# A layer norm without its root, and transposes ahead of the third score unit, in an attention and expert kernel on eight cores

## The chip, the cores and the metric

The kernel runs on one Trainium2 chip, on all 8 cores of it at once. A core has TensorE (PE in the profile; its weight loads are PEld), VectorE (DVE), ScalarE (ACT), GpSimd (POOL) and SyncE (SP, which here only issues DMAs). The metric is the device time in microseconds of the slowest core, the median over the runs.

## The reference

The input `L0_attn_x` has 16 sequences of 512 tokens with 128 channels. Each sequence goes through a causal attention of 16 heads of 64 and a small mixture of experts, with layer norms around both:

```python
x = x + _layernorm(_L0_attn_ref(_layernorm(x), Wq, Wk, Wv, Wproj, q_rms_w, k_rms_w, omega, u))
x = x + _layernorm(_L0_ffn_ref(_layernorm(x), router_weight, e_bias, gate_w, ...))

def _layernorm(x, axis=-1, eps=1e-05):
    m = jnp.mean(x, axis=axis, keepdims=True)
    v = jnp.var(x, axis=axis, keepdims=True)
    return (x - m) / jnp.sqrt(v + eps)

# in _L0_attn_ref
q, k, v = ((x @ W).reshape(B, T, H, D) for W in (Wq, Wk, Wv))
q = _rmsnorm(q, q_rms_w)          # q / sqrt(mean(q*q) + 1e-5) * w, over the 64 channels of a head
k = _rmsnorm(k, k_rms_w)
gate = softplus(einsum('bthd,hd->bht', k, u_n) / sqrt(D))
bias = -dist * softplus(omega) * slopes * gate            # causal, else -inf
attn = softmax(q @ k.T / sqrt(D) + bias)
y = (attn @ v).reshape(B, T, H * D) @ Wproj
```

Queries and keys are normed over their head after the product. A factor that all channels of a token share (the root of the first layer norm) therefore leaves them but for the 1e-5: with c = x - mean and s = var + 1e-5, the root mean square of (c/sqrt(s)) W plus 1e-5 equals that of c W plus 1e-5 s, up to the factor s. The values keep the factor 1/sqrt(s).

## The kernel before, in words

A core has two sequences, t = 0 and t = 1. A prologue (t = -1 in the code) norms the first one, transposes it (`xT`), makes queries and keys of the first 8 heads (eight pieces `qk0`, split into a high and a low part, three matmuls each, L928 to L930), gate logits (`gl`) and values (`v0`). Then `iteration(t)` runs 8 slots m for each sequence, one for each pair of heads. I write slot (t, m).

A slot on TensorE is: score units 0 and 1 of pair m (L954 for query by key in three parts, L962 for the bias), attention by values of the two heads of the pair before (`pv`, L985, 40 pairs of small matmuls for each head), the pieces of `ahead_of_third_unit(t, m)`, score unit 2 (the last key blocks, narrower), and the pieces of `behind_third_unit(t, m)`. Which pieces a slot has is written by hand in `FIRST_SLOTS` and `SECOND_SLOTS`: `tq`, `tk` transpose queries and keys of the next pair (L935), `ty` transposes outputs y of an earlier pair (L993), `qk0`/`qk1`/`v0`/`v1` are products of the coming group of heads or sequence, `al` transposes the bias rows (L1024), `xT`/`xnT` a normed input, `gate`, `up`, `route`, `proj` and others belong to the experts. In before only `xT` and `xnT` (and `tq`, `tk` in slot (0,0)) stand ahead of the third unit.

All these pieces and the two `pv` take their PSUM bank from a ring of four, in the order of `ALL_PIECES`: `free_bank` lets TensorE begin a piece only when the piece four places earlier has been evacuated. In a slot whose pieces are pv, pv, tq, tk, ty, c1, c2, c3, c4, the transposes `ty` take the bank of the slot's first pv (free once VectorE has normalised that head, L1381 `y_pair`), c1 that of the second pv, c2 that of `tq` (free once ACT has rounded it to `q_hi`, L708, and DVE has taken the remainder `q_lo`, L1387), c3 that of `tk` (`k_hi` L713, `k_lo` L1394), c4 that of `ty` (ACT's `yT`, L736).

ACT takes in a slot the exps of the three units (L698, two each), the evacuations of the pieces, the squares and copies of the products (L760, L750) and roots. DVE takes in order: normalise two heads (L1376 reciprocal, L1381), then piece by piece `q_lo`, `k_lo`, the scaling of the pair after next (`scale_pair`, L1414), sums of squares (L1401 `ssq`), copies of values for t = 0 (L1624), and whatever else stands in `iteration(t)` (bias columns, L1455 to L1472, at the end of slot (0,2); weights of the routing, L1559 to L1573, behind the two normalises of slot (1,6)). POOL masks the probabilities (L585), and makes the root of the layer norm (L554 variance plus eps, L557 power -1/2).

At the start DVE takes statistics of the first sequence (L1269, L1272), the norm of `u` (L1300 to L1303), then the normed tiles (L1306, subtract and multiply, behind POOL's root), the low part of Wk (L1294 `split_w`), `unit_u` (L1320), the low part of the transposed input (L1609 `xT_lo`), the low part of Wq, `wqk` (L1314 `query_scale`, which needs the four small columns `wcol` of the norm weights), and then the sums of squares of the products (L1401). SP issues xin, Wk, constants, Wq, `wcol` four times, WkT, Wv, and the remaining weights.

## Time and profile before

| what | value |
|---|---|
| median of 2 runs | 253.74 us (253.35 to 254.13) |
| profiled execution, time | 253.79 us |
| its span on the slowest core, core 4 | 252.1 us (other cores 249.9 to 251.7) |
| granted TensorE clock, mean of a core | 0.991 to 0.997 of full |
| busy on core 4: PE, DVE, ACT, POOL | 226.3, 174.0, 142.0, 52.8 us |

The span runs from the first to the last instruction on the core, the time of the execution also has what lies around it, here 1.7 us. In rows of a timeline the columns are: start in us, duration in us, engine, line, operation, output <- inputs, shape, count, and in brackets the idle time of the engine just before the row with the instruction that ended it. DVE is busy for more than two thirds and TensorE for nine tenths: a short wait of the one for the other shows in brackets, slot by slot.

### The profile page before, as it was taken

How to read it: one execution, taken by the hardware profiler on the slowest of the kernel's cores; microseconds unless marked ns; L12 is line 12 of the kernel's file. 1: busy time of each engine (PE TensorE's matmuls, PEld its weight loads, DVE VectorE, ACT ScalarE, POOL GpSimd, SP SyncE). 2: the span in 40 equal slices, each digit the busy share in tenths (PEclk: the TensorE clock that was granted, in tenths of full speed). 3: DMA queues.
4: the chain of work that ended last, by engine and by line, in shares of the span. 5: the costliest groups of instructions: out<-in, count | busy, mean ns of one | idle time of the engine just before them, and what ended most of it. 6: DMA issues, size and time to landing. Idle time of an engine off the chain costs nothing.

```text
span 252.1 us, 6675 instructions; the slowest of 8 cores (249.9 to 252.1 us)
## 1 busy us (share of the span) xinstructions
PE 226.3 (90%) x2675; PEld 186.1 (74%) x2675; DVE 174.0 (69%) x494; ACT 142.0 (56%) x309; POOL 52.8 (21%) x114
## 2 busy tenths in 40 slices
PE   0398899989999999999999889999979999999892
PEld 0285678768778788687897677676767888998691
DVE  2769765968965958938608684787985468577943
ACT  3379597796687977667816855835363221425120
POOL 0650592032021120220201240202020212100142
PEclk9999799999999999999999999999999999999999
DMA  4797001000000000000000000000000000000011
GB/s 117 242 275 234 19 0 44 3 0 4 3 0 3 4 1 3 3 0 3 3 0 3 1 3 3 1 3 3 0 3 3 1 3 0 3 0 0 4 42 42
DMA packets 5550, 6.76 MB, mean 27 GB/s; under 512 B 1200, under 2 KB 3632, under 8 KB 5520
## 3 DMA queue, kind: packets, MB, share of 16 engines
q1 hardware_dynamic: 5168, 6.06, 8.3%
q8 instruction: 21, 0.34, 0.6%
q10 hardware_dynamic: 352, 0.28, 0.3%
q14 instruction: 9, 0.07, 0.1%
HBM read 5.82 MB, written 0.52 MB: 25 GB/s over the span
## 4 chain that ended last, share of the span: by engine, by line
PE 59%; DVE 21%; ACT 10%; issue 5%; POOL 2%; DMA 2%; POOLq 0%; DVEq 0%; ACTq 0%
PE ps_work L985 13%; PE ps_scores L954 13%; PE ps_work L928 6%; PE ps_work L929 4%; PE ps_work L930 4%; PE ps_scores L962 3%; PE ps_work L1126 3%; ACT probs L698 3%; DVE q_lo L1387 3%; PE ps_work L1066 3%; ACT q_hi L708 3%; DVE ssq L1401 2%; DVE qk L1414 2%; PE ps_work L1191 2%; DMA xin<-in_x 2%
## 5 line engine op out<-in xcount | busy, mean ns | idle before, releaser
L698 ACT ACTIVATE probs<-ps_scores 128x384 f32<-128x384 f32 (+1 forms) x96 | 43.4, 528 | 30.5 <-PE ps_scores L962 30.3
L585 POOL TENSOR_SCALAR_AFFINE_SELECT probs<-probs 128x384 f32<-128x384 f32 x64 | 24.9, 422 | 110.8 <-ACT probs L698 110.8
L985 PE MATMUL ps_work<-v,probs 128*64 128x66 f32 x1280 | 40.9, 223 | 0.0
L985 PEld LDWEIGHTS ps_work<-v,probs 128*64 128x64 f32 x1280 | 38.6, 138 | 2.7 <-issue 2.6
L954 PE MATMUL ps_scores<-q_lo,k_hi 64*128 64x256 f32 (+2 forms) x128 | 28.5, 441 | 0.5 <-ACT probs L698 0.5
L1387 DVE SCALAR_TENSOR_TENSOR q_lo<-ps_work,wqk,q_hi 128x512 fp32r<-128x512 f32 x16 | 12.0, 750 | 21.6 <-ACT q_hi L708 21.6
L928 PE MATMUL ps_work<-w_lo,xT_hi 128*128 128x512 f32 x48 | 22.9, 477 | 4.2 <-DVE q_lo L1387 2.7
L1401 DVE TENSOR_REDUCE ssq<-sq 128x8 f32<-128x512 f32 x32 | 21.0, 681 | 4.5 <-ACT sq L760 3.8
L760 ACT ACTIVATE sq<-ps_work 128x512 f32<-128x512 f32 x32 | 19.4, 607 | 5.3 <-DVE ssq L1401 3.6
L1414 DVE TENSOR_TENSOR qk<-qk,rms 128x512 f32<-128x512 f32 x32 | 21.4, 707 | 0.1
L954 PE MATMUL ps_scores<-q_hi,k_lo 64*128 64x256 f32 (+2 forms) x128 | 20.8, 320 | 0.0
L954 PE MATMUL ps_scores<-q_hi,k_hi 64*128 64x256 f32 (+2 forms) x128 | 20.8, 319 | 0.0
L929 PE MATMUL ps_work<-w_hi,xT_lo 128*128 128x512 f32 x48 | 20.1, 419 | 0.0
L962 PE MATMUL ps_scores<-alibi_queries,alibi_keys 64*128 64x512 bf16 (+3 forms) x128 | 20.0, 307 | 0.0
L930 PE MATMUL ps_work<-w_hi,xT_hi 128*128 128x512 f32 x48 | 19.8, 413 | 0.0
L935 PE MATMUL ps_work<-consts,qk 128*128 128x128 f32 x128 | 18.1, 284 | 1.6 <-DVE qk L1414 1.6
L750 ACT ACTIVATE qk<-ps_work 128x512 f32<-128x512 f32 x32 | 19.5, 610 | 0.0
L954 PEld LDWEIGHTS ps_scores<-q_lo,k_hi 64*128 64x128 f32 x128 | 12.4, 190 | 7.6 <-issue 5.8
L935 PEld LDWEIGHTS ps_work<-consts,qk 128*128 128x128 f32 x128 | 14.1, 144 | 3.9 <-issue 2.2
L928 PEld LDWEIGHTS ps_work<-w_lo,xT_hi 128*128 128x128 f32 x48 | 9.8, 204 | 9.6 <-DVE q_lo L1387 6.1
L1381 DVE TENSOR_TENSOR y_pair<-ps_work,rsum 128x256 f32<-128x256 f32 x32 | 13.6, 425 | 2.1
L928 PE MATMUL ps_work<-xnT_lo,gu_hi 128*128 128x512 f32 (+1 forms) x34 | 13.0, 383 | 1.9 <-DVE q_lo L1387 1.6
(212 smaller groups left out, 458.1 us busy)
## 6 DMA issues: line engine op xcount, KB each, us to landing
hT<-in_gate_up_T SPq DMA_DIRECT2D x3, 256.0 KB, 6.7
dn<-in_down_T SPq DMA_DIRECT2D x1, 576.0 KB, 9.4
xin<-in_x SPq DMA_DIRECT2D x2, 256.0 KB, 4.3
hT<-in_Wk SPq DMA_DIRECT2D x2, 256.0 KB, 6.8
hT<-in_Wq SPq DMA_DIRECT2D x2, 256.0 KB, 8.0
probs<-in_WkT SPq DMA_DIRECT2D x1, 512.0 KB, 7.6
hT<-in_Wv SPq DMA_DIRECT2D x2, 256.0 KB, 9.4
wp<-in_Wproj SPq DMA_DIRECT2D x1, 512.0 KB, 9.4
```

Source lines behind the costliest of these rows:

```text
L585: last = pool.affine_select(out=v, in_=v, compare_op=ALU.is_ge, fill=0.0, base=0, pattern=[[0, len(cols)], [1, P]], channel_multiplier=-1)
L698: act.activation(pr[2 * (m % 2) + b][:, c0:c0 + n], ps_s[(3 * m + k) % 2][b][:, skipped:skipped + n], ACT.Exp).then_inc(exp_ready, 1)
L928: pe.matmul(dst, lhs_hi, rhs_lo, start=True, stop=False)
L929: pe.matmul(dst, lhs_lo, rhs_hi, start=False, stop=False)
L930: return pe.matmul(dst, lhs_hi, rhs_hi, start=False, stop=True)
L935: last = pe.transpose(dst[:, n * P:(n + 1) * P], tok[:, n, 2 * m:2 * m + 2, :].rearrange("p h d -> p (h d)"), ident[:, :])
L954: pe.matmul(ps_s[n_unit % 2][b][:, c:c + n], lhs[half_of(b), keys], rhs[half_of(b), queries], start=lhs is kh and rhs is ql, stop=False)
L962: last.append(pe.matmul(ps_s[n_unit % 2][b][:, c + n - WIDTH[j]:c + n], alT[m // 4][half_of(b), keys], alQ[half_of(b), m % 4, T - WIDTH[j] ...
L985: last = pe.matmul(y[rows_, i * P:i * P + VW], pr[h % 4][:, at:at + P // 2], vg[g][:, j, c:c + VW], start=(j == 0), stop=(j == i))
L1387: dve.scalar_tensor_tensor(out=q_lo[m % 2][:, :], in0=bank(t, "tq", m)[:, :], scalar=wqk[:, 0:1], in1=q_hi[m % 2][:, :].bitcast(F32), op0= ...
L1401: dve.tensor_reduce(ssq[:, 1 - is_k(i), tile_of(i), :], sq[i % 2][:, :].rearrange("p (h d) -> p h d", d=D), AX_X, ALU.add).then_inc(ssq_re ...
L1414: dve.tensor_tensor(tokens, tokens, rms[:, g, :, 1 - is_q, in_group].unsqueeze(3).to_broadcast([P, NT, 2, D]), ALU.mult).then_inc(q_scaled ...
```

## The change

The change has four parts.

1. A table `TURNS_AHEAD` says how many of a slot's `xT`, `xnT`, `tq`, `tk`, `ty` go ahead of the third score unit. They stand first in the lists, so `tq` and `tk` go ahead in 15 slots of 16 (all but (1,7), which has none), and one `ty` in 12 of them: (0,2) to (0,7) and (1,1) to (1,6). Slot (0,0) had its two there before. On ACT `q_hi` and `k_hi` go ahead of the third unit's exps likewise; `yT` stays behind them. DVE's order in the slots doesn't change with the table.
2. The first layer norm only subtracts the mean (`centred`, one operation where two were, no wait for POOL's root). Variance plus 1e-5, times 1e-5, goes to `eps_rows`, which `mean_squares` adds in place of the constant. The values get POOL's root as a scale, in ACT's copy for t = 1 and in DVE's copy for t = 0; both wait for the root, which for the second sequence lies in a buffer of its own (`v_scale`).
3. On DVE at the start the norm of `u` and `unit_u` stand behind the centred tiles and the split of Wk.
4. On SP the constants go ahead of Wk, and WkT and Wv ahead of the four `wcol` columns.

```diff
+TURNS_AHEAD = {0: (2, 2, 3, 3, 4, 3, 3, 3), 1: (2, 3, 3, 3, 4, 3, 3, 0)}
 def ahead_of_third_unit(t, m):
-    kinds = ("tq", "tk") if (t, m) == (0, 0) else ("xT", "xnT")
-    return [p for p in others(t, m) if p[0] in kinds]
+    return [p for p in others(t, m) if p[0] in ("xT", "xnT", "tq", "tk", "ty")][:TURNS_AHEAD[t][m]]
...
+        v_scale = [ln_rs["ln1"], sb("v_scale1", [P, NT])]
+        eps_rows = sb("eps_rows", [P, NT, 1])
...
             sp.dma_start(xin[:, :, :], x_v[0]).then_inc(x_loaded, 16)
+            sp.dma_start(const[:, :], consts).then_inc(consts_in, 16)
             sp.dma_start(w_raw[:, w_cols("k", 0)], Wk[:, 0:BANK]).then_inc(w_loaded["k", 0], 16)
-            sp.dma_start(const[:, :], consts).then_inc(consts_in, 16)
             sp.dma_start(w_raw[:, w_cols("q", 0)], Wq[:, 0:BANK]).then_inc(w_loaded["q", 0], 16)
+            sp.dma_start(wkT, WkT).then_inc(wkT_in, 16)
+            sp.dma_start(w_raw[:, w_cols("v", 0)], Wv[:, 0:BANK]).then_inc(w_loaded["v", 0], 16)
             for dst, src in [
...
-            sp.dma_start(wkT, WkT).then_inc(wkT_in, 16)
-            sp.dma_start(w_raw[:, w_cols("v", 0)], Wv[:, 0:BANK]).then_inc(w_loaded["v", 0], 16)
...
                 if kind in ("v0", "v1") and t != 0:
+                    act.wait_ge(ln_rstd["ln1"], nth(t, off, 1, 0))
...
-                                   ACT.Copy).then_inc(v_ready, 1)
+                                   ACT.Copy, scale=v_scale[t + off][:, i:i + 1]).then_inc(v_ready, 1)
...
                             for kind, i in ahead_of_third_unit(t, m):
-                                piece(t, kind, i)
+                                if kind != "ty":
+                                    piece(t, kind, i)
...
+            def centred(t, off):
+                dve.wait_ge(ln_aggr["ln1"], nth(t, off, NT, NT - 1))
+                for i in range(NT):
+                    dve.tensor_scalar(normed[:, i, :], xin[:, i, :], ln_mv["ln1"][:, i, 0:1], None,
+                                      ALU.subtract).then_inc(centred_tile, 1)
+            def eps_of_rows(t, off):
+                dve.tensor_scalar(eps_rows[:, :, 0], ln_mv["ln1"][:, :, 1], EPS, EPS, ALU.add, ALU.mult).then_inc(eps_ready, 1)
...
-                dve.tensor_scalar(msq[:, :, :], ssq[:, is_q, :, :], 1.0 / D, EPS, ALU.mult, ALU.add).then_inc(msq_ready, 1)
+                dve.wait_ge(eps_ready, nth(t, off, 1, 0))
+                dve.scalar_tensor_tensor(out=msq[:, :, :], in0=ssq[:, is_q, :, :], scalar=1.0 / D,
+                                         in1=eps_rows[:, :, :].to_broadcast([P, NT, HG]), op0=ALU.mult,
+                                         op1=ALU.add).then_inc(msq_ready, 1)
...
-                    dve.tensor_copy(vg[g][:, i, 0:HG * VW].rearrange("p (h d) -> p h d", d=VW)[:, :, 0:D],
+                    dve.wait_ge(ln_rstd["ln1"], nth(t, off, 1, 0))
+                    dve.tensor_scalar(vg[g][:, i, 0:HG * VW].rearrange("p (h d) -> p h d", d=VW)[:, :, 0:D],
```

The first place where the order moves is the slot. On TensorE in slot (0,3) there stand before, from the second half of the third unit on (`qk` is the normed queries and keys whose transposes are `tq` and `tk`, `y_pair` the input of `ty`, `w_lo` by `xT_hi` the first matmul of a product):

```order
L954 MATMUL ps_scores<-q_lo,k_hi 128x256 x2
L954 MATMUL ps_scores<-q_hi,k_lo 128x256 x2
L954 MATMUL ps_scores<-q_hi,k_hi 128x256 x2
L962 MATMUL ps_scores<-alibi_queries,alibi_keys 128x256 x2
L935 MATMUL ps_work<-consts,qk 128x128 x8
L993 MATMUL ps_work<-consts,y_pair 128x128 x4
L928 MATMUL ps_work<-w_lo,xT_hi 128x512
L929 MATMUL ps_work<-w_hi,xT_lo 128x512
```

and in the changed kernel, from the attention by values (`v,probs`) to the first half of the third unit:

```order
L993 MATMUL ps_work<-v,probs 64x66 x40
L943 MATMUL ps_work<-consts,qk 128x128 x8
L1001 MATMUL ps_work<-consts,y_pair 128x128 x4
L962 MATMUL ps_scores<-q_lo,k_hi 128x256 x2
L962 MATMUL ps_scores<-q_hi,k_lo 128x256 x2
L962 MATMUL ps_scores<-q_hi,k_hi 128x256 x2
L970 MATMUL ps_scores<-alibi_queries,alibi_keys 128x128 x2
```

The twelve transposes have moved from behind the third unit to ahead of it, directly behind `pv`.

On ACT in the same slot there stand before, from the exps of its first unit on:

```order
L698 ACTIVATE probs<-ps_scores 128x512 x2
L698 ACTIVATE probs<-ps_scores 128x384 x4
L708 ACTIVATE q_hi<-ps_work,wqk 128x512
L713 ACTIVATE k_hi<-ps_work 128x512
L736 ACTIVATE yT<-ps_work 128x512
```

and in the changed kernel:

```order
L703 ACTIVATE probs<-ps_scores 128x512 x2
L703 ACTIVATE probs<-ps_scores 128x384 x2
L713 ACTIVATE q_hi<-ps_work,wqk 128x512
L718 ACTIVATE k_hi<-ps_work 128x512
L703 ACTIVATE probs<-ps_scores 128x384 x2
L741 ACTIVATE yT<-ps_work 128x512
```

The two roundings `q_hi` and `k_hi` have moved ahead of the third unit's exps, and `yT` has stayed behind them.

The second place is the start. On DVE there stand before, behind the statistics' first row (the rows with `probs` are the norm of `u`, its unit vector and columns, which lie in that buffer; `w_lo` is `split_w`, `wqk` is `query_scale`):

```order
L1272 BN_AGGR ln_mean_var<-ln_stats 128x2 x4
L1300 TENSOR_TENSOR probs<-probs 16x64
L1301 TENSOR_REDUCE probs<-probs 16x1
L1302 TENSOR_SCALAR probs<-probs 16x1
L1303 MEMSET probs 128x16
L1306 TENSOR_SCALAR normed<-xin,ln_mean_var,ln_rstd 128x128 x4
L1294 TENSOR_TENSOR w_lo<-hT,w_hi 128x512
L1320 SCALAR_TENSOR_TENSOR probs<-probs 16x64
L1609 TENSOR_TENSOR xT_lo<-ps_work,xT_hi 128x512
L1294 TENSOR_TENSOR w_lo<-hT,w_hi 128x512
L1314 SCALAR_TENSOR_TENSOR wqk<-wcol 128x1
```

and in the changed kernel:

```order
L1277 BN_AGGR ln_mean_var<-ln_stats 128x2 x4
L1291 TENSOR_SCALAR normed<-xin,ln_mean_var 128x128 x4
L1296 TENSOR_SCALAR eps_rows<-ln_mean_var 128x4
L1310 TENSOR_TENSOR w_lo<-hT,w_hi 128x512
L1319 TENSOR_TENSOR probs<-probs 16x64
L1320 TENSOR_REDUCE probs<-probs 16x1
L1321 TENSOR_SCALAR probs<-probs 16x1
L1322 MEMSET probs 128x16
L1333 SCALAR_TENSOR_TENSOR probs<-probs 16x64
L1625 TENSOR_TENSOR xT_lo<-ps_work,xT_hi 128x512
L1310 TENSOR_TENSOR w_lo<-hT,w_hi 128x512
L1327 SCALAR_TENSOR_TENSOR wqk<-wcol 128x1
```

The tiles stand directly behind the aggregates, the four operations on `u` and `unit_u` lie between the split of Wk and `xT_lo`, and `wqk` is where it was, ahead of the first sums of squares.

On SP's queue there stand before (`hT` holds the raw weights, `probs` WkT):

```order
L500 DMA xin<-in_x 128x4x128
L501 DMA hT<-in_Wk 128x512
L502 DMA consts<-in_consts 128x156
L503 DMA hT<-in_Wq 128x512
L510 DMA wcol<-in_q_rms_w 64x1 x2
L510 DMA wcol<-in_k_rms_w 64x1 x2
L511 DMA probs<-in_WkT 128x1024
L512 DMA hT<-in_Wv 128x512
```

and in the changed kernel:

```order
L505 DMA xin<-in_x 128x4x128
L506 DMA consts<-in_consts 128x156
L507 DMA hT<-in_Wk 128x512
L508 DMA hT<-in_Wq 128x512
L509 DMA probs<-in_WkT 128x1024
L510 DMA hT<-in_Wv 128x512
L517 DMA wcol<-in_q_rms_w 64x1 x2
L517 DMA wcol<-in_k_rms_w 64x1 x2
```

The four columns for `wqk` are issued behind WkT and Wv now.

## Rows read from the trace of the kernel before

**Rows 1.** The page: busy us (share of the span) and instructions by engine.

```profile
PE 226.3 (90%) x2675; PEld 186.1 (74%) x2675; DVE 174.0 (69%) x494; ACT 142.0 (56%) x309; POOL 52.8 (21%) x114
```

**Rows 2.** The chain of waits in slot (0,2): start, us, what.

```profile
51.81 0.68 ACT q_hi L708
52.52 0.76 DVE q_lo L1387
53.32 0.50 PE ps_work L928
```

**Rows 3.** Waits of PE's weight loads: us in total, times, longest.

```profile
PEld ps_work L928 <- DVE q_lo L1387: 9.0, 13, 1.7
...
PEld ps_work L985 <- issue: 2.6, 15, 0.2
...
PEld ps_work L928 <- DVE th L1579: 1.2, 2, 0.7
...
PEld ps_work L993 <- DVE y_pair L1381: 0.9, 2, 0.8
PEld ps_scores L954 <- ACT probs L698: 0.8, 2, 0.7
...
PEld ps_work L1024 <- DVE q_lo L1387: 0.6, 1, 0.6
...
PEld ps_work L928 <- DVE k_lo L1394: 0.4, 1, 0.4
```

**Rows 4.** Timeline of PE and DVE, end of slot (0,2) and slot (0,3).

```profile
53.32 0.19 PEld L928 LDWEIGHTS ps_work<-w_lo,xT_hi 128*128 128x128 f32 x1 [1.23 <-DVE q_lo L1387]
...
59.23 0.39 PE L954 MATMUL ps_scores<-q_lo,k_hi 64*128 64x256 f32 x2
...
60.39 1.09 PE L935 MATMUL ps_work<-consts,qk 128*128 128x128 f32 x8
...
60.66 0.42 DVE L1381 TENSOR_TENSOR y_pair<-ps_work,rsum 128x256 f32<-128x256 f32 x1
```

**Rows 5.** Timeline of PE and DVE in slot (0,7).

```profile
98.92 0.39 PE L954 MATMUL ps_scores<-q_lo,k_hi 64*128 64x256 f32 x2
...
101.20 0.42 DVE L1381 TENSOR_TENSOR y_pair<-ps_work,rsum 128x256 f32<-128x256 f32 x1
```

**Rows 6.** Timeline of PE and DVE in slot (1,6).

```profile
181.54 0.39 PE L954 MATMUL ps_scores<-q_lo,k_hi 64*128 64x256 f32 x2
...
183.06 0.42 DVE L1381 TENSOR_TENSOR y_pair<-ps_work,rsum 128x256 f32<-128x256 f32 x1
...
185.54 0.75 DVE L1387 SCALAR_TENSOR_TENSOR q_lo<-ps_work,wqk,q_hi 128x512 fp32r<-128x512 f32 x1
...
186.34 0.50 PE L928 MATMUL ps_work<-xnT_lo,gu_hi 128*128 128x512 f32 x1 [1.29 <-DVE q_lo L1387]
```

**Rows 7.** Timeline of DVE: the first norm, and the second's same operation.

```profile
7.50 2.12 DVE L1306 TENSOR_SCALAR normed<-xin,ln_mean_var,ln_rstd 128x128 f32<-128x128 f32 x4 [0.97 <-POOL ln_rstd L557]
...
66.23 1.11 DVE L1278 TENSOR_SCALAR normed<-xin,ln_mean_var,ln_rstd 128x128 f32<-128x128 f32 x4
```

**Rows 8.** Tile wcol: issues, ns, and start us; then us from issue to landing.

```profile
L510 SPq DMA_DIRECT2D wcol<-in_k_rms_w x2: 596/596/597, 4.0 to 4.6; - x2
...
DMA to landing us min/median/max: 6.1/6.4/7.2
```

**Rows 9.** Timeline of SP's WkT and Wv, POOL's Wv and DVE at the start.

```profile
5.24 0.59 SPq L511 DMA_DIRECT2D probs<-in_WkT  x1
5.87 0.43 SPq L512 DMA_DIRECT2D hT<-in_Wv  x1
...
14.03 0.69 DVE L1401 TENSOR_REDUCE ssq<-sq 128x8 f32<-128x512 f32 x1 [1.48 <-ACT sq L760]
15.18 0.61 POOL L593 CAST w_hi<-hT 128x512 fp32r<-128x512 f32 x1 [4.27 <-DMA hT<-in_Wv]
15.31 0.69 DVE L1401 TENSOR_REDUCE ssq<-sq 128x8 f32<-128x512 f32 x1 [0.59 <-ACT sq L760]
```

## The prediction before the run

> **What bounds the kernel now.** I read the page first. TensorE is busy for 226.3 us, far more than any other engine [rows 1], so the time is TensorE's work plus the gaps in it, and the question for every edit is which gap it closes or opens. The chain of waits says where the gaps are: in most slots it leaves TensorE between the transposes and the products behind them, goes over ACT's `q_hi` (0.68 us) and DVE's `q_lo` (0.76 us) and comes back to a first matmul L928 [rows 2]. That is the ring of four banks: the second product wants the bank of `tq`, which `q_lo` frees last. The waits of the weight loads put a size on it, since the loads run ahead of the matmuls and show the wait first [rows 3]. The reader is to see there that one releaser, `q_lo`, has 9.0 us in 13 waits, the longest 1.7, and that the other rows of this kind are small.
>
> **The turns, gross.** Six groups of waits lie at the pieces behind the third unit, or at that unit: 9.0, 1.2, 0.9, 0.8, 0.6 and 0.4 us, together 12.9 us in 21 waits [rows 3]. Not all of it is lost: a load that waits for nothing but its turn also shows idle time ahead of it, 2.6 us in 15 cases, 0.17 each [rows 3]. 21 times 0.17 is 3.6, so TensorE stands for 9.3 us. The change puts eight or twelve transposes ahead of the third unit, and ACT's `q_hi` and `k_hi` ahead of that unit's exps. Then the unit's own eight key by query rows lie between `tq` and the product that wants its bank, and `q_lo` has that time. If nothing else waited, all of the 9.3 us would go.
>
> **What comes late next.** `ty` takes the bank of the slot's first `pv`, which DVE's first `y_pair` frees, and `ty` is now reached earlier by the length of the third unit. DVE's place in the slot does not move with the table: its sums of squares follow ACT's squares, and ACT takes the third unit's exps later than before. So I leave DVE's times where they are and move TensorE alone. The transposes `tq` and `tk` take 1.09 us for eight [rows 4].
> - Slot (0,3). The third unit began at 59.23; the wait of slot (0,2), 1.23 less 0.17, goes, which makes 58.17; `ty` is reached 1.09 later, at 59.26. The first `y_pair` starts at 60.66 and takes 0.42: 61.08 [rows 4]. TensorE is held for 1.8 us. DVE is late there because bias columns stand ahead of the normalise.
> - Slot (0,7). The third unit began at 98.92, so `ty` is reached at 100.01; `y_pair` ends at 101.20 + 0.42 = 101.62 [rows 5]: 1.6 us.
> - Slot (1,6). 181.54 + 1.09 = 182.63 against 183.06 + 0.42 = 183.48 [rows 6]: 0.9 us. There the routing weights also stand ahead of `q_lo` on DVE, which starts only at 185.54, so of the 1.29 us that TensorE waited [rows 6] the part past this hold, 1.29 - 0.85 = 0.4, stays.
> - The waits for `th` (1.2 in two) come from ACT's work on the experts, which the change leaves: I let one of the two stay, 0.4 after the deduction [rows 3].
>
> Together 1.8 + 1.6 + 0.9 + 0.4 + 0.4 = 5.1 us come back. In the other slots I cost the hold at nothing, because DVE normalises during `pv` itself when nothing long stands ahead of it; `q_lo` and `k_lo` come earlier there, so the scaling and sums behind them on DVE do too. The turn term is 5.1 - 9.3 = -4.2 us. Its ends are -9.3, if no hold forms, and 0, if holds of the same size form in as many slots again. The exps of the third unit go 1 to 1.5 us later; the products behind that unit hide them, and the next slot's second unit, which needs those score banks, is still a whole first unit away. If that cover is gone, it is one wait for `probs` in each slot, of which the trace has 0.8 us in two now [rows 3].
>
> **The start.** DVE stood for 0.97 us for POOL's root, and then took 2.12 us for four tiles that took 1.11 us at 66.23, in the second sequence [rows 7]; it also had four small operations on `u` ahead. Without root and `u` the tiles start some 1.5 us sooner. They now run beside POOL's root instead of beside POOL's later work, so they may take either of the two durations. But `u`'s operations and `unit_u`, which waits for POOL, still stand ahead of `xT_lo` on DVE; by that queue I make `xT_lo`, and with it the first product, 0.7 us earlier. Behind it stands `query_scale`, and it needs the four `wcol` columns. Their last issue was at 4.6; WkT (0.59) and Wv (0.43) go ahead of it now, which makes 5.6 [rows 8, 9]. From issue to landing they took 6.1 to 7.2 us [rows 8], so 11.7 to 12.8; if instead they land only with the big transfers ahead of them, it is 15.2, where POOL got Wv [rows 9]. `query_scale` stands ahead of all sums of squares. Up to 12.8 it stops nobody, and the 0.7 us stay, 0.9 with the short tiles. At 15.2 the first sum, at 14.03 before [rows 9], starts near 15.8, and the 1.8 us, less the head start, are a loss of 1.1. I take a landing between the two, near 13.8: then the first sum starts at 14.3, late by 0.3, but there are 0.59 us of idle time ahead of the second [rows 9] that take this up, and of the head start some 0.3 us are left. Term: -0.3, with ends -0.9 and +1.1.
>
> By the Trainium skill ("DMA: Bandwidth & Descriptors", section "Queues, rings and completion order") the descriptors on each DMA engine are consumed in ring order, so small columns issued last would wait for what was issued ahead of them. By that rule the start is the far end above, a rival below.
>
> **The other edits.** The subtraction of the mean has one operation where there were two, on the same tiles: nothing to gain behind the start, since DVE took only 1.11 us for it in the second sequence [rows 7]. `eps_rows` is one small instruction for each sequence; the sum with a row instead of a constant has the same count of instructions; the scale on ACT's and DVE's copies of the values rides on an instruction that was there. POOL's root has long been made by the time values are copied, so the added wait stops nobody. I take 0 for all of it, with ends -0.5 and +1.2 (if the eight scaled copies on DVE, of the shape of `q_lo` and near its 0.76 us [rows 2], took a fifth longer).
>
> **Sum.** 253.79 (the profiled execution; the median of the runs is 253.74, so nothing is to be shifted) - 4.2 - 0.3 = 249.3 us, 1.8% less. Two per cent is about what a measurement of this kernel can tell from no change; 2% less is 248.7, so the forecast lies near that line.
>
> **Rivals.**
> 1. DVE keeps up. If its whole slot moves forward with `q_lo`, no hold forms: 253.79 - 9.3 - 0.3 = 244.2 us. For it speaks that in most slots DVE waits for ACT's `q_hi`, not the other way about [rows 2]; against it that the three late slots have other work ahead of the normalise, which no edit moves.
> 2. The gain is given back. As many holds again, 9 to 10 us, form in the slots that I costed at nothing, as DVE and ACT become the pace of the slot: 253 to 254 us. DVE's 174.0 us [rows 1] in their order leave room for that only if its waits grow.
> 3. Slower. One place: `ty` ahead of the third unit in 12 slots, each held by the first `y_pair`. From a mean hold of (9.3 + 0.3) / 12 = 0.8 us on, the change loses. At 1.4 us each, the mean of the three holds above, it is 253.79 - 9.6 + 16.8 = 261.0 us. Against it: in before `ty` waited for `y_pair` in two slots only, for 0.9 us [rows 3].
> 4. The columns in ring order. `wcol` lands behind Wv, DVE stands at `query_scale`, and the turns gain as forecast: 253.79 - 4.2 + 1.1 = 250.7 us. For it: the columns took 6.1 us and more for next to no bytes with the weights ahead of them [rows 8]. The rule named above says it; of this trace's landings none has columns behind both big transfers.
>
> **How the numbers follow.** Forecast (247.9 to 250.9) 0.45, rival 1 and what lies on the way to it 0.22, rival 2 0.18, rival 3 0.06, rival 4 0.09. The forecast lies 0.6 us above the 2% line, with some 0.2 of its 0.45 below it. So faster by over 2%: 0.22 + 0.22 = 0.44; slower by over 2%: 0.06; within 2% the rest, 0.50. The range for 8 in 10 reaches halfway down to rival 1, 245.3, and up to the edge of rival 2, 252.8.
>
> **What would show it.** Right: the wait of L928 for `q_lo` nearly gone, in its place `ty` (now ahead of the third unit) waiting for `y_pair` for 1 to 2 us in slots (0,3), (0,7) and (1,6) and hardly elsewhere; the first transposes of `xT` near 6.2 us; `wqk` starting between 12 and 15 us. Wrong: holds of `ty` in many slots, or in none; waits for `probs` at the first or second unit of a slot; a product that starts later than before at the beginning; the copies of the values longer than before.

## The result, and the profile after

The changed kernel took 257.89 us in the median of 11 runs (255.31 to 259.27), the kernel before beside it 253.92. The ratio is 1.0128, with a 95% interval of 1.0088 to 1.0169: slower by 1.3%, where 1.8% less was forecast, and outside the range. Medians, here and below, are of all executions; the ratios leave out those in the chip's slower state, in which cores have a lower clock and the time is some per cent longer.

The profiled execution took 255.75 us. The page has for its slowest core, core 3, by engine (busy us, share, instructions; to be held against [rows 1]):

```profile
PE 226.8 (89%) x2675; PEld 187.2 (74%) x2675; DVE 176.8 (70%) x496; ACT 143.2 (56%) x309; POOL 58.8 (23%) x114
```

The work of PE, DVE and ACT is the same to within two per cent; POOL's rows are 11% longer, but POOL is busy for a quarter of the span. What differs shows in the view of the cores, span and mean granted TensorE clock of each:

```profile
core 0: 251.2 us, clock 0.990
core 1: 250.8 us, clock 0.988
core 2: 253.3 us, clock 0.983
core 3: 254.0 us, clock 0.988
core 4: 253.8 us, clock 0.989
core 5: 253.9 us, clock 0.977
core 6: 253.8 us, clock 0.984
core 7: 249.5 us, clock 0.994
```

Before, the spans were 249.9 to 252.1 us at 0.991 to 0.997. Core 7, with the highest clock here, is at 249.5 about where the best cores of before were; the other seven are up to 4.5 us longer at less clock. So there are two questions: why core 7 didn't gain 4.5 us, and what slowed the others.

The profile shows one of the shorter executions. In the six of the 11 that took 257.89 us or more, the slowest core had a mean clock of 0.964 to 0.971; in the other five it had 0.983 to 0.988. So the longer executions are those in which the slowest core loses more of its clock.

**The turns on a core that keeps its clock.** From the first score unit of slot (0,0) to that of slot (1,7), core 7 took from 27.84 to 187.86, 160.02 us; core 0 of before, which also kept its clock, from 27.52 to 188.28, 160.76 us. The turns gained 0.74 us where 4.2 were forecast. By slots (us from one slot's first score matmul to the next one's):

| slot | (0,2) | (0,3) | (0,4) | (0,5) | (0,6) | (0,7) | (1,1) | (1,2) | (1,3) | (1,4) | (1,5) | (1,6) |
|---|---|---|---|---|---|---|---|---|---|---|---|---|
| before, core 0 | 10.09 | 10.04 | 10.02 | 9.45 | 10.14 | 10.86 | 17.89 | 9.40 | 9.46 | 13.66 | 11.94 | 13.22 |
| after, core 7 | 9.23 | 11.81 | 9.66 | 9.22 | 10.12 | 11.94 | 17.21 | 8.53 | 8.88 | 13.90 | 11.35 | 13.51 |

Seven slots gain, 0.2 to 0.9 us each; slots (0,3), (0,7), (1,4) and (1,6) lose. The waits say why. Of the weight loads on core 3, the rows that answer to [rows 3] are now

```profile
PEld ps_work L1001 <- DVE y_pair L1397: 5.4, 4, 2.2
...
PEld ps_work L936 <- DVE th L1595: 1.3, 1, 1.3
...
PEld ps_work L936 <- DVE q_lo L1403: 0.5, 1, 0.5
```

and of the matmuls themselves

```profile
PE ps_work L1001 <- DVE y_pair L1397: 4.5, 3, 2.0
...
PE ps_work L936 <- DVE th L1595: 0.9, 1, 0.9
```

The waits for `q_lo` went from 9.0 us to 0.5, as forecast, and `ty` waits for `y_pair` in three places, as forecast. But the view of the matmuls' waits of the kernel before, which the prediction didn't use, has far less to give than [rows 3]:

```profile
PE ps_work L928 <- DVE q_lo L1387: 4.3, 9, 1.3
...
PE ps_work L993 <- DVE y_pair L1381: 0.5, 1, 0.5
...
PE ps_scores L954 <- ACT probs L698: 0.5, 1, 0.5
...
PE ps_work L928 <- DVE th L1579: 0.3, 1, 0.3
...
PE ps_work L928 <- DVE k_lo L1394: 0.2, 1, 0.2
```

That is 5.8 us for the groups that make 12.9 us in the loads' view. At 53.32 one and the same gap is 1.23 us long for the load and 0.79 for the matmul (the chain's and the load's row are [rows 2, 4]): the load engine had ended its share 0.44 us ahead of the matmuls, which were still busy. A load's wait counts TensorE's last matmuls as a gap. The matmuls' view in turn gives too little: slot (0,2), in which this gap was the only one, became 0.86 us shorter. In the eight slots of the table without a hold of over 0.8 us, the loads' waits of before (core 0) come to 5.2 us after the prediction's deduction, the matmuls' to 3.4, and the slots gained 4.2. In the other four, 3.4 were lost.

**The hold in slot (0,3), and the clock.** TensorE's timeline of core 7 in that slot (idle time ahead of a row in brackets):

```profile
56.56 1.21 PE L943 MATMUL ps_work<-consts,qk 128*128 128x128 f32 x8
59.74 0.66 PE L1001 MATMUL ps_work<-consts,y_pair 128*128 128x128 f32 x4 [1.97 <-DVE y_pair L1397]
...
61.48 0.50 PE L936 MATMUL ps_work<-w_lo,xT_hi 128*128 128x512 f32 x1
61.81 0.40 PE L937 MATMUL ps_work<-w_hi,xT_lo 128*128 128x512 f32 x1
```

and of core 3:

```profile
59.56 1.21 PE L943 MATMUL ps_work<-consts,qk 128*128 128x128 f32 x8
62.74 0.66 PE L1001 MATMUL ps_work<-consts,y_pair 128*128 128x128 f32 x4 [1.96 <-DVE y_pair L1397]
...
65.13 0.79 PE L936 MATMUL ps_work<-w_lo,xT_hi 128*128 128x512 f32 x1
65.72 0.63 PE L937 MATMUL ps_work<-w_hi,xT_lo 128*128 128x512 f32 x1
...
67.34 0.39 PE L937 MATMUL ps_work<-w_hi,xT_lo 128*128 128x512 f32 x1
```

The hold is the same, but on core 3 the matmuls behind it take 0.63 us instead of 0.40 until 66.9. The view of windows names the cause (columns: window, length, busy time and count of PE, PEld, DVE, ACT, POOL, then the granted clock, the DMA share and GB/s); core 3 behind the hold, then core 7 in the same stretch of the slot:

```profile
63.30:67.00 3.70, 3.70 (x25) 2.65 (x24) 2.57 (x5) 1.36 (x3) 1.21 (x4) 0.55 0.01 2
```

```profile
60.30:64.00 3.70, 3.70 (x30) 2.66 (x29) 3.58 (x6) 2.42 (x6) 1.86 (x4) 1.00 0.01 2
```

TensorE is busy for the whole of both windows, at 0.55 and at 1.00 of its clock: 1.2 GHz for most of the one, 2.4 in the other. The slot is 13.3 us long on cores 1 to 6 and 11.8 on cores 0 and 7. So six cores of eight pay 1.5 us in this slot on top of the hold; core 5 pays it again behind the hold of slot (0,7). Cores 0, 5 and 6 also fall to half clock near 236 to 239 us, behind a wait of 1.0 us at L1186 for `hT`, and there lose 1.6 us more.

The kernel before has such falls too. At the start of its core 4, the core of the page, TensorE waits 1.64 us for `qk`, and the matmuls behind it take 0.63 us:

```profile
25.86 1.09 PE L935 MATMUL ps_work<-consts,qk 128*128 128x128 f32 x4 [1.64 <-DVE qk L1414]
...
27.18 0.63 PE L929 MATMUL ps_work<-w_hi,xT_lo 128*128 128x512 f32 x1
```

Core 7 of before shows the same, six cores have the same wait without the fall, and core 2 falls behind the 1.0 us wait for `hT` (63.3 us from the first score unit of slot (1,7) to the end, against 61.6). In slot (0,3) no core of before falls.

DVE on core 7 shows what makes the hold: the bias columns of slot (0,2), which still stand ahead of the normalise.

```profile
56.92 0.18 DVE L1471 SCALAR_TENSOR_TENSOR gz<-gz,gsp 128x32 f32<-128x32 f32 x1
...
58.69 0.45 DVE L1488 TENSOR_TENSOR alibi_tok<-alibi_rest,alibi_tok 128x32 bf16<-128x32 f32 x2
58.95 0.18 DVE L1392 RECIPROCAL rsum<-ps_work 128x4 f32<-128x4 f32 x1
59.26 0.42 DVE L1397 TENSOR_TENSOR y_pair<-ps_work,rsum 128x256 f32<-128x256 f32 x1
```

**The start.** The first score unit began at 27.45 to 29.55 us on the eight cores of before, 28.2 in the mean, and at 27.60 to 30.84 now, 28.9. On core 3, the slowest, from the timelines of SP, ACT, PE and DVE:

```profile
2.76 0.43 SPq L509 DMA_DIRECT2D probs<-in_WkT  x1
3.23 0.43 SPq L510 DMA_DIRECT2D hT<-in_Wv  x1
3.70 3.27 SPq L517 DMA_DIRECT2D wcol<-in_q_rms_w  x2
7.02 1.26 SPq L517 DMA_DIRECT2D wcol<-in_k_rms_w  x2
...
10.18 0.63 ACT L664 ACTIVATE w_hi<-hT 128x512 fp32r<-128x512 f32 x1 [6.12 <-DMA hT<-in_Wk]
...
13.70 0.77 PE L936 MATMUL ps_work<-w_lo,xT_hi 128*128 128x512 f32 x1 [0.41 <-issue]
...
15.61 0.16 DVE L1327 SCALAR_TENSOR_TENSOR wqk<-wcol 128x1 f32<-128x1 f32 x1 [1.41 <-DMA wcol<-in_k_rms_w]
```

Wk, needed first, reached ACT at 6.8 to 10.2 us on the eight cores, where the kernel before had it at 4.6 to 6.9: the constants are issued ahead of it now, and WkT and Wv hard behind. On DVE the split of Wk waits for that, the operations on `u` and `unit_u` queue behind the split, and the first product starts at 10.4 to 13.7 us (before: 10.4 to 11.9). `wqk` came at 13.8 to 15.6 us (before 10.9 to 12.3).

### The profile page after: what moved, and what is told of

It is laid out like the page before. It is cut to its first block, busy times and chain, and to the rows that moved or that the text cites. A ratio compares the mean times of both kernels' runs of the same rounds, so it can differ in the third digit from the quotient of the medians.

```text
span 254.0 us, 6698 instructions; the slowest of 8 cores (249.5 to 254.0 us)
## 1 busy us (share of the span) xinstructions
PE 226.8 (89%) x2675; PEld 187.2 (74%) x2675; DVE 176.8 (70%) x496; ACT 143.2 (56%) x309; POOL 58.8 (23%) x114
## 4 chain that ended last, share of the span: by engine, by line
PE 68%; DVE 16%; ACT 6%; issue 4%; DMA 3%; POOL 1%; SPq 0%; POOLq 0%; DVEq 0%; ACTq 0%
PE ps_scores L962 14%; PE ps_work L993 13%; PE ps_work L936 6%; PE ps_work L943 5%; PE ps_work L938 5%; PE ps_work L937 5%; PE ps_scores L970 3%; DMA hT<-in_Wk 3%; PE ps_work L1131 3%; PE ps_work L1001 3%; PE ps_work L1071 3%; PE ps_work L1196 2%; PE ps_scores L1140 2%; DVE th L1595 1%; ACT probs L703 1%
## 5 line engine op out<-in xcount | busy, mean ns | idle before, releaser
L590 POOL TENSOR_SCALAR_AFFINE_SELECT probs<-probs 128x384 f32<-128x384 f32 x64 | 30.8, 513 | 112.3 <-ACT probs L703 112.3
L1430 DVE TENSOR_TENSOR qk<-qk,rms 128x512 f32<-128x512 f32 x32 | 23.6, 776 | 0.1
L936 PE MATMUL ps_work<-w_lo,xT_hi 128*128 128x512 f32 x48 | 22.2, 462 | 0.4 <-issue 0.4
L713 ACT ACTIVATE q_hi<-ps_work,wqk 128x512 fp32r<-128x512 f32 x16 | 11.1, 692 | 12.3 <-PE ps_work L943 12.3
L1403 DVE SCALAR_TENSOR_TENSOR q_lo<-ps_work,wqk,q_hi 128x512 fp32r<-128x512 f32 x16 | 11.9, 747 | 6.8 <-ACT q_hi L713 6.8
L943 PEld LDWEIGHTS ps_work<-consts,qk 128*128 128x128 f32 x128 | 13.8, 142 | 3.2 <-issue 2.2
L1392 DVE RECIPROCAL rsum<-ps_work 128x4 f32<-128x4 f32 x32 | 5.7, 178 | 12.1 <-PE ps_work L993 11.9
```

Source lines behind the costliest of these rows:

```text
L590: last = pool.affine_select(out=v, in_=v, compare_op=ALU.is_ge, fill=0.0, base=0, pattern=[[0, len(cols)], [1, P]], channel_multiplier=-1)
L936: pe.matmul(dst, lhs_hi, rhs_lo, start=True, stop=False)
L943: last = pe.transpose(dst[:, n * P:(n + 1) * P], tok[:, n, 2 * m:2 * m + 2, :].rearrange("p h d -> p (h d)"), ident[:, :])
L1430: dve.tensor_tensor(tokens, tokens, rms[:, g, :, 1 - is_q, in_group].unsqueeze(3).to_broadcast([P, NT, 2, D]), ALU.mult).then_inc(q_scaled ...
```

## The experiments

The changes compete for the slowest of eight cores, so I give the ratio to the kernel before with its interval, and the profiled spans where they say more. Five theories stand in what was expected. A: the turns gain little since the matmuls waited little, the hold makes the clock fall, the start loses. B: the turns gain as forecast, the layer norm loses. C: the start doesn't count. D: the clock falls for the load, not for the gap. E: the holds come from the general pace of ACT and DVE.

| run | median us | ratio | interval |
|---|---|---|---|
| changed kernel | 257.89 | 1.0128 | 1.0088 to 1.0169 |
| turns_only | 253.95 | 1.0005 | 0.9980 to 1.0030 |
| norm_only | 255.03 | 1.0058 | 1.0030 to 1.0086 |
| old_queue | 255.43 | 1.0064 | 1.0030 to 1.0097 |
| ty_behind | 252.83 | 0.9973 | 0.9935 to 1.0011 |
| two_slots | 257.52 | 1.0165 | 1.0098 to 1.0231 |
| hold_filled | 255.86 | 1.0097 | 1.0064 to 1.0131 |
| alibi_later | 256.88 | 1.0119 | 1.0060 to 1.0178 |
| scale_late | 256.59 | 1.0108 | 1.0029 to 1.0187 |
| best | 249.69 | 0.9841 | 0.9791 to 0.9891 |
| best2 | 250.35 | 0.9840 | 0.9788 to 0.9892 |
| u_early | 250.03 | 0.9845 | 0.9790 to 0.9900 |
| turns_best | 249.74 | 0.9825 | 0.9763 to 0.9888 |

**The parts apart.** `turns_only` is the kernel before with the new table and ACT's order:

```diff
+TURNS_AHEAD = {0: (2, 2, 3, 3, 4, 3, 3, 3), 1: (2, 3, 3, 3, 4, 3, 3, 0)}
-    kinds = ("tq", "tk") if (t, m) == (0, 0) else ("xT", "xnT")
+    return [p for p in others(t, m) if p[0] in ("xT", "xnT", "tq", "tk", "ty")][:TURNS_AHEAD[t][m]]
```

> The kernel before with the table of turns and ACT's order alone. Theory A (the turns gain nothing: the matmuls waited only 5.3 us before, and the three holds of ty give 4.5 back; and the hold of some 2 us in slot (0,3) lets TensorE's clock fall on most cores, 1.5 us each): 254 to 256.5 us, no core's time from its first score unit on shorter than before by over 1.2 us, slot (0,3) near 11.8 us, near 13.3 on the cores whose clock falls. Theory B (the turns gain as forecast, the loss lies in the layer norm and the start): 249 to 251 us.

It came out the same as before, at 253.95 us. One core (core 4) kept its clock until the last 3 us of the span: 159.66 us from its first score unit to that of slot (1,7), 1.1 less than before, its slot (0,3) 11.79 us long. On the other seven that slot took 13.3 to 14.8 us. Theory B is out, and A holds, though the time came out 0.05 us below its range.

`norm_only` is the changed kernel with the rule of before for the turns:

> The changed kernel with the turns of before: layer norm, DVE's order at the start and SP's queue alone. Theory A: only the start loses, some 0.7 us on the mean of the cores and 2 to 3 us on the slowest; from the first score unit on it is as before: 254.5 to 256 us. Theory B: it has the whole loss and the turns' gain is missing: 258 us or more.

255.03 us, slower by 0.6%, and no core's clock fell before the last 3 us of the span. The first score unit began at 27.7 to 30.4 us, 28.6 in the mean. The four executions with the start of before (before, `turns_only`, `two_slots`, `turns_best`) have means of 28.2, 27.6, 27.8 and 27.7, so this figure alone moves by 0.6 us; the five with the changed start (changed kernel, `norm_only`, `ty_behind`, `hold_filled`, `alibi_later`) have 28.9, 28.6, 28.5, 29.3 and 29.2. So the start costs some 1.1 us on the mean of the cores, and on the slowest one some 1.6 (28.3 to 29.6 against 29.5 to 30.8). The two parts add to 0.6%, the whole is 1.3%; the intervals just leave room for both. A small interaction shows: slot (1,6) takes 13.2 us in `turns_only` as in `norm_only`, and 13.5 in the changed kernel.

**The start.** `old_queue` is the changed kernel with SP's issues in the order of before:

```diff
             sp.dma_start(xin[:, :, :], x_v[0]).then_inc(x_loaded, 16)
-            sp.dma_start(const[:, :], consts).then_inc(consts_in, 16)
             sp.dma_start(w_raw[:, w_cols("k", 0)], Wk[:, 0:BANK]).then_inc(w_loaded["k", 0], 16)
+            sp.dma_start(const[:, :], consts).then_inc(consts_in, 16)
...
-            sp.dma_start(wkT, WkT).then_inc(wkT_in, 16)
-            sp.dma_start(w_raw[:, w_cols("v", 0)], Wv[:, 0:BANK]).then_inc(w_loaded["v", 0], 16)
             for dst, src in [
...
+            sp.dma_start(wkT, WkT).then_inc(wkT_in, 16)
+            sp.dma_start(w_raw[:, w_cols("v", 0)], Wv[:, 0:BANK]).then_inc(w_loaded["v", 0], 16)
```

> The changed kernel with SP's issues in the order of before. Theory A (WkT and Wv, issued early, slow the landing of Wk and Wq, and wcol lands behind them): first weights in SBUF by 6 to 7 us, wqk near 12, the first score unit at 26.5 to 27.5 us on all cores, the whole 1 to 2 us shorter: 255.5 to 257 us. Theory C (the start costs nothing on the end, as other waits follow): same as the changed kernel, 257.9.

The first score unit came at 26.4 to 27.2 us on all cores, and the ratio is 1.0064 against 1.0128 with the changed queue, some 1.6 us less. The same two rows on core 3:

```profile
4.62 0.63 ACT L664 ACTIVATE w_hi<-hT 128x512 fp32r<-128x512 f32 x1 [0.57 <-DMA hT<-in_Wk]
...
11.48 0.16 DVE L1327 SCALAR_TENSOR_TENSOR wqk<-wcol 128x1 f32<-128x1 f32 x1 [0.91 <-DMA wcol<-in_k_rms_w]
```

Theory C has little left: the queue's order costs at the first score unit on every core, and probably at the end, where the two intervals just overlap. Whether by Wk's landing or by `wcol`, `scale_late` was to tell. It is the changed kernel, queue and all, with `query_scale` taken out of the way of the first sums:

```diff
                         split_w("q", 0)
-                        query_scale()
                         u_columns()
...
                     if (kind, i) == ("qk0", 4):
+                        query_scale()
                         gate_weights()
```

> The changed kernel with query_scale on DVE behind the fifth sum of squares, SP's queue as changed. Theory F (the start loses by wcol, behind which DVE's queue stands): the first score unit at 26.5 to 27.5 us on all cores as with the queue of before, 255.5 us. Theory G (it loses by the first weights, which land late with WkT and Wv issued right behind them): the first product stays at 10.4 to 13.7 us, the first score unit at 27.3 to 30.5 us, 257 to 258 us.

The first score unit came at 26.5 to 29.1 us, 27.75 in the mean: between the two, 1.2 us better than the changed kernel and 1.0 worse than `old_queue`. Wk reached ACT at 6.0 to 9.3 us, and the first product still started at 9.7 to 12.8. In the means of the eight cores the first product comes at 11.7 us in the changed kernel, 11.3 in `scale_late` and 9.9 in `old_queue`, and the first score unit 17.2, 16.5 and 16.9 us later. So 1.9 of the 2.2 us that `old_queue` gains are there at the first product, which needs Wk and not `wqk` (theory G), and `wqk` holds up what follows by some 0.8 us (theory F). Neither holds alone; the time, 256.59 us, has an interval that takes in both forecasts. How much of Wk's delay comes from the constants ahead of it, and how much from WkT and Wv behind it, no run separated.

**The holds and the clock.** `ty_behind` puts `ty` behind the third unit in four slots:

```diff
-TURNS_AHEAD = {0: (2, 2, 3, 3, 4, 3, 3, 3), 1: (2, 3, 3, 3, 4, 3, 3, 0)}
+TURNS_AHEAD = {0: (2, 2, 3, 2, 4, 3, 3, 2), 1: (2, 3, 3, 3, 3, 3, 2, 0)}
```

> The changed kernel with ty behind the third unit again in slots (0,3), (0,7), (1,4) and (1,6). Theory A: the holds of 2.0, 1.6 and 0.9 us go, waits of 0.5 to 1 us for q_lo come back in some of them, and with the long hold the clock's fall in slots (0,3) and (0,7) goes on all cores: 253 to 255.5 us. Theory D (the clock falls for another reason, such as the denser work ahead of it): the holds go, but cores still show half clock near 60 us, and the time stays above 256.

252.83 us, by the ratios 1.5% less than the changed kernel and a shade better than expected, with the bad start still in it. Slot (0,3) took 10.9 us on all eight cores and none was at half clock near 60 us. But slot (1,6) got worse: `q_lo` stands behind the routing weights there, and on core 0

```profile
182.39 0.80 PE L936 MATMUL ps_work<-xnT_lo,gu_hi 128*128 128x512 f32 x1 [1.82 <-DVE q_lo L1403]
```

with half clock behind it on six cores. A gap of 1.8 us in another place, for another reason, does the same as the hold.

`two_slots` adds the turns of slots (0,2) and (0,3) alone to the kernel before:

```diff
+TURNS_AHEAD = {0: (2, 0, 3, 3, 1, 0, 0, 0), 1: (0, 0, 0, 0, 1, 0, 0, 0)}
```

> The kernel before, with its own turns in all slots but (0,2) and (0,3), which have those of the change (ty ahead of the third unit in both). Theory A (the hold of 2 us in slot (0,3) is what lets the clock fall): slot (0,2) is 0.9 us shorter, slot (0,3) 1.8 us longer on a core that keeps its clock and 3.3 on the others, which are most: 255 to 256 us. Theory D (the clock falls because of all the denser slots together): slot (0,3) near 11.8 us on all cores, no half clock near 60 us: 254.5 us.

Five cores had half clock near 61 us and a slot (0,3) of 13.3 us, three kept their clock at 11.8. 257.52 us, slower than expected for A, and slower than all the turns together (253.95): there the other slots pay for this one. Slot (0,2) was only 0.3 us shorter (9.79), not 0.9. The falls with so few denser slots speak against theory D; the next run decides.

`hold_filled` is the changed kernel with TensorE kept busy in the hold of slot (0,3). The added matmuls do nothing for the output, as the third unit overwrites them:

```diff
                     for kind, i in ahead_of_third_unit(t, m):
+                        if (t, m, kind) == (0, 3, "ty"):
+                            pe.wait_ge(exp_ready, nth(t, 0, N_S, 2 * (3 * m) + 1))
+                            for f in range(8):
+                                pe.matmul(ps_s[(3 * m + 2) % 2][f % 2][:, 0:BANK], w_hi[:, 0:P], xT_hi[:, :],
+                                          start=True, stop=True)
                         piece(t, kind, i)
```

> The changed kernel with eight matmuls of 128x512 between tk and ty of slot (0,3), into the third unit's score banks, where they are overwritten: they do no work of the reference and only keep TensorE busy in the hold, 8 times 0.23 = 1.9 us. Theory A (TensorE's idle time in the hold lets the clock fall): the hold's length stays, slot (0,3) near 11.8 us on all cores and no half clock there: 256 to 257 us. Theory D (the clock falls for the load, not for the gap): half clock near 60 us stays on most cores, 257.5 to 259 us.

TensorE's timeline of core 2, on which the changed kernel's clock had fallen in this slot:

```profile
59.19 1.21 PE L943 MATMUL ps_work<-consts,qk 128*128 128x128 f32 x8
60.16 2.09 PE L1121 MATMUL ps_scores<-xT_hi,w_hi 128*128 128x512 f32 x8
62.41 0.66 PE L1001 MATMUL ps_work<-consts,y_pair 128*128 128x128 f32 x4 [0.16 <-DVE y_pair L1402]
...
64.14 0.50 PE L936 MATMUL ps_work<-w_lo,xT_hi 128*128 128x512 f32 x1
64.48 0.40 PE L937 MATMUL ps_work<-w_hi,xT_lo 128*128 128x512 f32 x1
```

`ty` starts as late as it did, 3.2 us behind the first transpose, and the slot takes 11.8 us on all eight cores, with no half clock there. Theory D is out: with the same matmuls as before the gap and more load in it, the clock stays. In slot (0,7), which was not filled, it fell on cores 3 and 6. The time is 255.86 us, ratio 1.0097 against 1.0128; with the start, the holds themselves and slot (0,7) still in it, the two intervals overlap, and that eight useless matmuls make the kernel faster is likely but not shown. The Trainium skill ("TensorE: Matmul & The Clock Gate", section "Part 1: The HAM clock gate") tells the same way round: activity of the array is what releases the throttle. This run agrees, 13.3 us against 11.8.

`alibi_later` takes away what makes the holds: the bias columns go behind `q_lo` and `k_lo` of the next slot.

```diff
                         if kind == "tk":
+                            if t == 0 and m == 3:
+                                alibi_columns(t, 0, 1)
+                            if t == 0 and m == 7:
+                                alibi_columns(t, 1, 0)
...
-                    if t == 0 and m == 2:
-                        alibi_columns(t, 0, 1)
-                    if t == 0 and m == 6:
-                        alibi_columns(t, 1, 0)
```

> The changed kernel with DVE's bias columns of slots (0,2) and (0,6) moved behind q_lo and k_lo of the next slot, so that they don't stand ahead of the normalises there. Theory A (the holds of slots (0,3) and (0,7) are made by that work on DVE): both holds go, ty waits under 0.3 us in them, no half clock near 60 and 102 us; the bias rows' transposes may wait up to 1 us: 253 to 255.5 us. Theory E (the normalise is late for ACT's and DVE's pace in general): holds of 1 us and more stay, 256.5 to 258 us.

The holds of `ty` went in both slots, so the bias columns did make them. But the time is 256.88 us, no gain that can be told: on core 2

```profile
60.05 0.66 PE L1001 MATMUL ps_work<-consts,y_pair 128*128 128x128 f32 x4
...
62.36 0.40 PE L938 MATMUL ps_work<-w_hi,xT_hi 128*128 128x512 f32 x1
64.78 0.38 PE L1032 MATMUL ps_work<-ident_bf,alibi_tok 128*128 128x128 bf16 x4 [2.02 <-DVE alibi_tok L1488]
```

the transposes of the bias rows now wait 2.0 us for the same columns, and the clock falls behind that gap on six cores. Slot (0,7) likewise has a wait of 1.69 us for them in place of its hold. So A is right about which instructions, and moving them only moves the wait. My reading, which no run tests further, is near E: over slots (0,2) and (0,3) DVE has a fixed amount to do ahead of some piece of TensorE's.

**Versions without the costs.** `best` has the queue of before and the turns of before in the slots that lose:

```diff
+TURNS_AHEAD = {0: (2, 2, 3, 0, 4, 3, 3, 0), 1: (2, 3, 3, 3, 3, 3, 0, 0)}
```

> The changed kernel with SP's queue of before, the turns of before in slots (0,3), (0,7) and (1,6), and ty behind in (1,4). Theory A: the start gains 0.5 to 1.5 us on before, the slots that are left gain 0.2 to 0.9 us each, 4.3 in sum, no clock falls: 248 to 250.5 us. Theory D or E: 251.5 to 254 us.

249.69 us, ratio 0.9841. Its slot (0,3) has `ty` behind the third unit, and a hold all the same, on core 2 of 1.64 us,

```profile
59.64 0.66 PE L1001 MATMUL ps_work<-consts,y_pair 128*128 128x128 f32 x4 [1.64 <-DVE y_pair L1397]
```

so that the slot takes 11.6 us; no core fell to half clock there. Its profiled execution took 253.16 us: core 0 fell to half clock at 17.6 us, behind a wait of 1.69 us for WkT, and began its first score unit only at 31.7 us, the others at 25.8 to 28.3. `best2` has two pieces ahead there, `(2, 2, 3, 2, 4, 3, 3, 0)`:

> The kernel of run best with tq and tk ahead of the third unit in slot (0,3) too. There that slot took 11.6 us, and with two ahead 10.9 in run ty_behind: 0.7 us shorter than best, 248.5 to 249.5 us. If q_lo's place on ACT doesn't matter there, as in best, 249.7.

The slot takes 10.9 us as expected, the profiled cores span 245.6 to 248.9 us, and the ratio is 0.9840: no difference from `best` that can be told. Slots (0,2) and (0,3) together take 20.13 us before, 21.04 in the changed kernel, 20.83 in `best` and 20.12 in `best2` (cores that kept their clock): what TensorE gains in the first of them it gives back in the second, in the best of these versions.

`u_early` is `best2` with the operations on `u` ahead of the split of Wk on DVE:

```diff
             eps_of_rows(-1, 1)
-            split_w("k", 0)
             dve.wait_ge(u_in, 32)
...
             dve.memset(u_cols[:, :], 0.0)
+            split_w("k", 0)
```

> Run best2 with DVE's four operations on u ahead of the split of Wk, behind the centred tiles. If unit_u's wait for POOL is on the path to the first product, the first score unit comes 0.3 to 0.6 us earlier and the whole is 248 to 249 us; if the first weights' landing is, nothing changes.

The first score unit stayed where it was, 27.0 us in the mean against 27.0, and the ratio too: no sign that the start waits for `unit_u`. This is not quite clean: four cores of this execution fell to half clock behind the 1.66 us wait for `qk` at the start, against one in `best2`, and on the cores that did not fall the unit comes at 26.3 against 26.9 us, a difference of the size of that figure's scatter. `turns_best` is the kernel before with the table of `best2` and nothing else of the change:

> The kernel before with the table of best2 and nothing else of the change. If the turns carry the gain of best2 and the layer norm with its order at the start the rest (0.8 us at the first score unit): 250 to 250.8 us. If the layer norm brings nothing, the same as best2, near 249; if it brings all, 253.5.

249.74 us, ratio 0.9825: the same as `best2`, which has the layer norm as well. The turns in the slots where they pay carry the gain, some 4 us. The layer norm with the queue of before lets the first score unit begin 0.6 us earlier (27.0 against 27.7), no more than that figure's scatter, and nothing of it can be told in the time.

## Why the prediction was wrong, step by step

- **What bounds the kernel** (TensorE's gaps behind `tk`, made by `q_lo`): right. Those waits went, and seven of the eight slots in the table without a hold are 0.2 to 0.9 us shorter.
- **The gross gain, 9.3 us**: this term was mis-sized. The step that failed is to take the waits of the loads, less 0.17 us each, for TensorE's loss. At the first product a load is ahead of its matmul by more, 0.44 us in the gap at 53.32. The matmuls' own waits of the same groups were 5.8 us. With them, less the 5.1 that come back, the sum is -0.7, and -0.74 us was measured on a core that kept its clock. That these agree so well is in part luck: slot by slot the matmuls' waits give too little gain (3.4 us where 4.2 came) and too little loss.
- **The holds, 1.8, 1.6 and 0.9 us**: right in place and size. Measured 1.96 in slot (0,3), 1.69 in (0,7) and 0.89 in (1,6), together the 4.5 us of the matmuls' view. The wait for `th` was 0.9 instead of 0.4; the rest of the wait for `q_lo`, put at 0.4, shows at the load alone (0.5).
- **What a hold costs**: missing. The prediction priced a gap at its length. Behind the gap of 2 us six cores in eight lost another 1.5 us at 1.2 GHz; with the gap filled (`hold_filled`), none did. The trace of before had such a price to show, half clock behind the 1.64 us wait on core 4, and none behind the waits of 1.3 us in slot (1,6); a hold of 1.8 us was forecast without asking what it might do to the clock. With `ty` behind the third unit in four slots (`ty_behind`) the ratio is 1.5% lower, which is what the holds and their falls cost together, less what that run's own gap of 1.82 us costs.
- **The start, -0.3 us**: wrong in sign, and for a reason that was not among the terms. The first transposes came at 5.4 to 6.5 us, near the 6.2 that was named as a sign of being right. What failed is that `xT_lo` comes 0.7 us earlier. In the mean of the cores it came 0.6 later (10.9 against 10.4), as Wk itself landed up to 5 us later, with only the small constants put ahead of it but WkT and Wv hard behind it; with the queue of before (`old_queue`) it came at 9.1. The later first product was a named sign of being wrong. Second, one core's start was to do, where the slowest of eight decides and the landings spread by over 3 us. `wqk` was taken at 13.8 us and came at 13.8 to 15.6, sized about right for most cores, but by another way: the last issue was put at 5.6 us and came at 6.2 to 7.9, as the issues ahead of it took longer, while issue to landing took 6.0 to 8.1 us against 5.1 to 7.6 before.
- **The other edits at nothing**: `best2` against `turns_best` shows no loss. Slot (1,6) of the changed kernel is 0.3 us longer than with the turns alone, within the ends that were given.
- **The rivals**: the second gave 253 to 254 us, and the turns alone came out there (253.95), but not by its way: no holds formed in the slots that were put at nothing. The third, holds of `ty` in 12 slots, named the side but not the way; there were three. The fourth, the columns in ring order, came true in what it does: on core 3 `wcol` was in SBUF at 15.6 us. The rule of the Trainium skill that was cited there ("DMA: Bandwidth & Descriptors", section "Queues, rings and completion order") agrees with that row. But some 2.4 of the 3.4 us by which `wcol` came later in the mean of the cores are the later issue, so that the row doesn't prove the rule. The price of this rival alone, up to 1.1 us, does not make the result.
- **The range**: its lower end, 245.3 us, is called halfway to rival 1; halfway from 249.3 to 244.2 is 246.8.

What stays open: why the same gap of 2 us lets the clock fall on six cores and not on the other two, why a wait of 1.0 us near the end does so on some cores where waits of 1.3 us in slot (1,6) never did, and how much more than 0.3 us the two parts cost together than apart.

## What to carry to other kernels

Look at a gap of TensorE in both views: the waits of the weight loads begin while the last matmuls still run and here gave too much (5.2 us in eight slots), the waits of the matmuls too little (3.4), and the slots' own lengths told (4.2). Where an edit makes one long gap out of many short ones, look on every core at the granted clock behind the longest gaps that the trace has, and count the slowed matmuls with it. On a queue of loads at the start, look also at what is issued close around the first thing needed: here its landing moved by 2 to 3 us, differently on each core, and the slowest core sets the end.

## What the runs showed of the hardware

- A gap of 1.97 us on TensorE was followed by half clock on six cores of eight, and by full clock on the other two of the same execution; one of 1.82 us (`ty_behind`) likewise on six of eight; one of 1.64 us (`best`, slot (0,3)) on none. At half clock core 3 ran its matmuls at 0.63 us for some 3 us. With matmuls in the gap of slot (0,3) all eight cores kept the clock there.
- The gap's length alone does not order the falls. The wait of 1.64 us at the start was followed by half clock on two cores of before and on none of `turns_only`; the wait of 1.0 us for `hT` near the end on one core of before, three of the changed kernel and five of `hold_filled`; the wait of 1.3 us in slot (1,6) of before, `norm_only` and `best2` on none.
- The issues of the first two columns of 0.2 KB took SP 0.55 us each in the median of the eight cores before (0.52 to 0.60, but 0.92 on core 1 and 1.67 on core 3), and 1.3 us with WkT and Wv ahead of them (0.53 to 2.18): an issue itself can take more than twice as long.
- The same start, unchanged, put the first score unit at 28.2, 27.6, 27.8 and 27.7 us in the mean of the eight cores in four executions: differences of less than 0.6 us there say nothing.
